# Two small transformer layers in one kernel: finer waits in attention, split output projections, a halved last slot, one transfer merged

### What does this kernel compute?

```python
def reference(x, ...):
    h = patches(x) @ W_proj.T + b_proj + pos_emb               # 16 images x 36 tokens, width 256
    h = layernorm(h + attn0(h))                                # 16 heads of 16, 4 key heads; silu MLP of 1024
    h = layernorm(h + ffn0(h))                                 # ternary weights, squared relu, low-rank part
    h = layernorm(h + attn1(h))                                # 16 heads, rotary, causal, out @ Wout
    return layernorm(h + moe(h))

# in both attentions
scores = jnp.einsum('bhqd,bhkd->bhqk', q, k) * SCALE           # masked causally
out = jnp.einsum('bhqk,bhkd->bhqd', jax.nn.softmax(scores), v)
# attn0 only: h = out @ W1.T; h = h * sigmoid(h); return h @ W2.T

# moe
top_idx, top_score = argmax(logits), sigmoid(max(logits))      # one of 8 experts a token
hmid = jax.nn.silu(xe @ g) * (xe @ u)                          # inner width 512
acc + hmid @ d                                                 # and a shared expert
```

### Which lines change?

- First transfer: the first two chunks of patches of the first half come in one transfer instead of two; eight warming matmuls instead of seven.
- `scores`: the mask matmuls of banks 0 and 1 wait for the first subtraction of the set before, those of banks 2 and 3 for the second.
- `values`: the loop over the four groups of `weights` is outermost, and each group waits for its own copy.
- The last set's normalization in the second layer is done in two halves, and `heads` waits for each.
- Output projections of the second half of the tokens (the first two chunks in the first layer, all in the second) are done by sets, 144 columns at a time.
- Last slot: the two VectorE passes, the transposes, the copy and the down matmuls go by halves of the inner width. `slot_tokens(1)` stands ahead of `slot_up(0)`.

```diff
-            for c in range(2):
-                sp.dma_start(pat_sb[:, c, cols(0)], patches[c, :, cols(0)]).then_inc(L["patches6" if c else "patches0"], 16)
-            for j in range(1, 3):
+            for j in range(3):
                 half_images(0, j)
...
             for s in range(SLOTS):
-                act.wait_ge(hmT_done, s + 1)
                 if s >= 2:
                     act.wait_ge(y_done, s - 1)
-                nc.scalar.activation(hmT[:, s % 2, :, :], bank(5).rearrange("p (c t) -> p c t", c=IC),
-                                     ACT.Copy).then_inc(hmT_out, 1)
+                n = IC // halves(s)
+                for part in range(halves(s)):
+                    act.wait_ge(hmT_done, s + part + 1)
+                    nc.scalar.activation(hmT[:, s % 2, part * n:(part + 1) * n, :],
+                                         bank(middle_bank(part))[:, 0:n * P].rearrange("p (c t) -> p c t", c=n),
+                                         ACT.Copy).then_inc(hmT_out, 1)
...
+                if n == 2 * SETS - 1:
+                    V.tensor_tensor(into[:, 0], o17[:, 0, :, 0:HD], whole[:, 0], ALU.mult).then_inc(o_half, 1)
+                    V.tensor_tensor(into[:, 1], o17[:, 1, :, 0:HD], whole[:, 1], ALU.mult).then_inc(o_norm, 1)
+                else:
+                    V.tensor_tensor(into, o17[:, :, :, 0:HD], whole, ALU.mult).then_inc(o_norm, 1)
...
-                V.scalar_tensor_tensor(h, h, 1.0, bank(1 + 2 * (s % 2)), ALU.add, ALU.mult).then_inc(gated, 1)
-                dve.wait_ge(gated, s + 1)
-                V.scalar_tensor_tensor(h, h, 0.5, bank(2 + 2 * (s % 2)), ALU.mult, ALU.mult).then_inc(mids_ready, 1)
+                for part in range(halves(s)):
+                    at = slice(part * INNER // halves(s), (part + 1) * INNER // halves(s))
+                    V.scalar_tensor_tensor(h[:, at], h[:, at], 1.0, bank(1 + 2 * (s % 2))[:, at], ALU.add,
+                                           ALU.mult).then_inc(gated, 1)
+                    dve.wait_ge(gated, s + part + 1)
+                    V.scalar_tensor_tensor(h[:, at], h[:, at], 0.5, bank(2 + 2 * (s % 2))[:, at], ALU.mult,
+                                           ALU.mult).then_inc(mids_ready, 1)
...
-            keep_warm(7, 0)
+            keep_warm(8, 0)
...
-                if n % SETS:
-                    pe.wait_ge(s_sub, 2 * n)
                 for g in range(4):
+                    if n % SETS and g % 2 == 0:
+                        pe.wait_ge(s_sub, 2 * n - 1 + g // 2)
...
-                pe.wait_ge(ring_free, max(ring[("p", n, 3)] + 1, values_at(n)))
                 pe.wait_ge(p_pad, 1)
                 if n:
                     pe.wait_ge(o_norm, n)
-                for r in range(2):
-                    for c in range(DC):
-                        for g in range(4):
+                pe.wait_ge(ring_free, max(ring[("p", n, 0)] + 1, values_at(n)))
+                for g in range(4):
+                    for r in range(2):
+                        for c in range(DC):
+                            if r and c and g < 3:
+                                pe.wait_ge(ring_free, ring[("p", n, g + 1)] + 1)
...
-            pe.wait_ge(ring_free, ring[("o", SETS - 1)] + 1)
-            for i in range(HC, 2 * HC):
+            pe.wait_ge(mid_ready, HC - 2)
+            for s in range(2, SETS):
+                pe.wait_ge(ring_free, ring[("o", s)] + 1)
+                for m in range(2):
+                    for k in range(DC):
+                        last = mm(ps[:, m, (s - 2) * 4 * SEQ:(s - 1) * 4 * SEQ], w1_sb[:, k, m * P:(m + 1) * P],
+                                  oT[:, k, s * 4 * SEQ:(s + 1) * 4 * SEQ], start=(k == 0), stop=(k == DC - 1))
+                    if s == SETS - 1:
+                        last.then_inc(up_done, 1)
+            for i in range(HC + 2, 2 * HC):
                 first_up(i)
...
-            pe.wait_ge(ring_free, ring[("o", 2 * SETS - 1)] + 1)
-            down(2, 1, wo_sb, oT, DC, lambda k: None)
+            for s in range(2, SETS):
+                pe.wait_ge(ring_free, ring[("o", SETS + s)] + 1)
+                of = slice((s - 2) * 4 * SEQ, (s - 1) * 4 * SEQ)
+                for m in range(DC):
+                    for k in range(DC):
+                        last = mm(ps[:, model(2, 1) + m, of], wo_sb[:, k, m * P:(m + 1) * P],
+                                  oT[:, k, s * 4 * SEQ:(s + 1) * 4 * SEQ], start=(k == 0), stop=(k == DC - 1))
+                    if s == SETS - 1:
+                        last.then_inc(down_done, 1)
...
             pe.wait_ge(base_ready, NT - 2)
+            slot_tokens(1)
             slot_up(0, 0)
             slot_up(0, 1)
             pe.wait_ge(base_ready, NT)
-            slot_tokens(1)
```

More of the change, by code:

```diff
@@ L209, in program @@
         L = {n: sem("in_" + n) for n in (
-            "patches0", "patches1", "patches2", "patches3", "patches4", "patches5", "patches6", "wp0", "wp1", "wp2",
+            "patches0", "patches1", "patches2", "patches3", "patches4", "patches5", "wp0", "wp1", "wp2",
             "wp3", "wp4", "wp5", "bias", "small", "consts", "qkv0",
@@ L235, in program @@
         o_norm = sem("o_norm")
+        o_half = sem("o_half")
         up_done = sem("up_done")
@@ L320, in xe_bank, with halves, middle_bank @@
             return (2, 4, 3)[t // 2]
+        def halves(s):
+            return 2 if s == SLOTS - 1 else 1
+        def middle_bank(part):
+            return 0 if part else 5
         def cols(H):
@@ L842, in scores_norm @@
                     dve.wait_ge(ring_full, ring[("o", n - 2)] + 1)
-                V.tensor_tensor(osb[:, n % 2, :, :].rearrange("p r (h d) -> p r h d", d=HD), o17[:, :, :, 0:HD],
-                                srec.rearrange("p (r h) -> p r h", r=2).unsqueeze(3).to_broadcast([P, 2, 16, HD]),
-                                ALU.mult).then_inc(o_norm, 1)
+                whole = srec.rearrange("p (r h) -> p r h", r=2).unsqueeze(3).to_broadcast([P, 2, 16, HD])
+                into = osb[:, n % 2, :, :].rearrange("p r (h d) -> p r h d", d=HD)
+                if n == 2 * SETS - 1:
[3 more added lines that the diff above has]
+                    V.tensor_tensor(into, o17[:, :, :, 0:HD], whole, ALU.mult).then_inc(o_norm, 1)
             def attention(layer):
@@ L1166, in embed @@
                 pe.wait_ge(L[f"wp{k}"], 16)
-                pe.wait_ge(L["patches6" if H == 0 and k == 1 else f"patches{3 * H + k // 2}"], 16)
+                pe.wait_ge(L[f"patches{3 * H + k // 2}"], 16)
                 last = mm(ps[:, 4 + 2 * H + m, 0:HALF], wp_sb[:, k, m * P:(m + 1) * P], pat_sb[:, k, cols(H)],
@@ L1283, in heads @@
             def heads(n):
-                pe.wait_ge(o_norm, n + 1)
                 into = bank(ring_place("o", n))
                 for r in range(2):
+                    if n == 2 * SETS - 1 and r == 0:
+                        pe.wait_ge(o_half, 1)
+                    else:
+                        pe.wait_ge(o_norm, n + 1)
                     for c in range(DC):
@@ L1621, in slot_middle @@
             def slot_middle(s):
-                pe.wait_ge(mids_ready, s + 1)
                 if s:
                     pe.wait_ge(hmT_out, s)
-                for c in range(IC):
-                    last = tr(bank(5)[:, c * P:(c + 1) * P], mids[:, s % 2, c * P:(c + 1) * P], ident)
-                last.then_inc(hmT_done, 1)
+                n = IC // halves(s)
+                for part in range(halves(s)):
+                    pe.wait_ge(mids_ready, s + part + 1)
+                    for c in range(n):
+                        at = (part * n + c) * P
+                        last = tr(bank(middle_bank(part))[:, c * P:(c + 1) * P], mids[:, s % 2, at:at + P], ident)
+                    last.then_inc(hmT_done, 1)
             def slot_down(s):
-                pe.wait_ge(hmT_out, s + 1)
                 if s:
@@ L1635, in slot_down @@
                 for k in range(IC):
+                    if k % (IC // halves(s)) == 0:
+                        pe.wait_ge(hmT_out, s + 1 + k // (IC // halves(s)))
                     begin = DOWN0 + k * D
```

### Where does the old version spend its time?

The page is one execution under the profiler, slowest core; times in us unless marked ns, Lnnn a source line. Parts: engine busy times, 40 slices in busy tenths (PEclk is TensorE's granted clock), DMA queues, the critical chain, the costliest instruction groups (busy, mean ns, idle before and its releaser), DMA issues.

```text
span 266.1 us, 5783 instructions
## 1 busy us (share of the span) xinstructions
PE 246.7 (93%) x2343; PEld 174.9 (66%) x2343; DVE 155.4 (58%) x344; ACT 94.3 (35%) x207; POOL 54.4 (20%) x79
## 2 busy tenths in 40 slices
PE   8999999999999999999988998999999899999970
PEld 4676787777777769986657777787677244444430
DVE  0147879946695477687779656765542334444442
ACT  1152675533200859802757343014100122222220
POOL 8000000010001047631000001210710373222233
PEclk9999999999999999999999999997999999999996
DMA  6960000039900410029500001995244241000000
GB/s 202 381 271 0 2 5 2 2 134 424 390 2 0 161 78 0 0 78 421 214 2 2 6 2 41 403 341 88 59 115 120 64 109 42 17 11 11 15 17 12
DMA packets 10137, 28.25 MB, mean 106 GB/s; under 512 B 2284, under 2 KB 7344, under 8 KB 8448
## 3 DMA queue, kind: packets, MB, share of 16 engines
q1 hardware_dynamic: 8048, 24.28, 25.5%
q0 software_dynamic: 1056, 2.23, 3.0%
q10 hardware_dynamic: 1008, 1.38, 1.5%
HBM read 25.06 MB, written 3.28 MB: 107 GB/s over the span
## 4 chain that ended last, share of the span: by engine, by line
PE 67%; DVE 15%; ACT 6%; issue 4%; DMA 3%; POOL 2%; SPq 1%; POOLq 1%; DVEq 0%
PE ps L1614 11%; PE ps L1345 7%; PE ps L1372 6%; PE ps L1529 5%; PE ps L1637 5%; PE ps L1261 4%; PE ps L1536 4%; PE ps L1202 4%; PE ps L1278 3%; DMA ex<-in_patches 3%; PE ps L1230 2%; DVE small L824 2%; DVE soft L832 2%; ACT late L567 2%; PE ps L1249 2%
## 5 line engine op out<-in xcount | busy, mean ns | idle before, releaser
L1614 PE MATMUL ps<-ex,soft 128*64 x64 | 30.4, 599 | 0.7 <-ACT soft L713 0.7
L1616 PE MATMUL ps<-ex,soft 128*64 128x512 f32 x64 | 30.4, 600 | 0.0
L1529 PE MATMUL ps<-hT,sh 128*128 128x288 f32 x64 | 18.1, 441 | 0.5 <-DVE big L1037 0.5
L1261 PE MATMUL ps<-cst,soft 128*128 128x128 f32 x128 | 17.6, 279 | 0.8 <-ACT ex L552 0.3
L1278 PE MATMUL ps<-ex,late 128*64 128x34 f32 x512 | 16.5, 225 | 1.5 <-ACT late L567 1.5
L1278 PEld LDWEIGHTS ps<-ex,late 128*64 128x64 f32 x512 | 15.6, 138 | 3.1 <-ACT late L567 2.4
L1153 DVE SCALAR_TENSOR_TENSOR big<-big,ps 128x512 f32<-128x512 f32 x8 | 5.5, 687 | 20.5 <-ACT big L720 20.5
L1372 PE MATMUL ps<-oT,w_sb 128*128 128x288 f32 x64 | 16.2, 409 | 0.7 <-ACT oT L572 0.5
L567 ACT ACTIVATE late<-ps 128x288 f32<-128x288 f32 x32 | 13.1, 410 | 9.9 <-PE ps L1261 9.4
L1614 PEld LDWEIGHTS ps<-ex,soft 128*64 128x64 f32 x64 | 8.0, 136 | 13.0 <-issue 12.1
L729 ACT ACTIVATE oT<-ps 128x512 f32<-128x512 f32 x8 | 4.8, 597 | 32.9 <-PE ps L1627 32.9
(11 more groups left out here) (204 smaller groups left out, 514.9 us busy)
## 6 DMA issues: line engine op xcount, KB each, us to landing
ex<-in_experts SPq DMA_DIRECT2D x8, 1536.0 KB, 10.8
w_sb<-in_w SPq DMA_DIRECT2D x2, 1024.0 KB, 6.7
sh<-in_shared SPq DMA_DIRECT2D x1, 1536.0 KB, 6.7
ex<-in_patches SPq DMA_DIRECT2D x5, 288.0 KB, 7.5
slot_in<-late SPq DMA_DIRECT2D x8, 128.5 KB, 13.6
soft<-slot_in SPq DMA_DIRECT2D x8, 128.5 KB, 2.4
sh<-in_w_fc SPq DMA_DIRECT2D x1, 1024.0 KB, 6.5
ex<-in_w_proj SPq DMA_DIRECT2D x1, 1024.0 KB, 7.1
```

The costliest lines, as they stand in the source:

```text
L1261: last = tr(into[:, j * P:(j + 1) * P], soft[:, n % 2, 2 * t:2 * t + 2, :].rearrange("p a b -> p (a b)"), ident)
L1529: last = mm(ps[:, up_bank(i, g), 0:HALF], sh[:, at + k * INNER + m * P:at + k * INNER + (m + 1) * P], hT[:, k, cols(H)], start=(k == 0), s ...
L1614: mm(into[0:PART, :], xsT[:, s % 2, k, 0:PART], ex[:, bass.ds(expert[s] * EW + begin, INNER)], start=(k == 0), stop=(k == DC - 1))
L1616: last = mm(into[PART:SLOT, :], xsT[:, s % 2, k, PART:SLOT], ex[:, s * EW + begin:s * EW + begin + INNER], start=(k == 0), stop=(k == DC - 1))
```

### How fast was the old version?

| what | before |
| --- | --- |
| time, median of 3 runs (lowest to highest) | 267.71 us (267.64 to 267.81) |
| the profiled execution's own time, its span | 267.94 us, 266.1 us |
| mean granted TensorE clock | 0.986 |
| busy: TensorE matmul, VectorE, ScalarE, GpSimd | 246.7, 155.4, 94.3, 54.4 us |
| chain that ended last: TensorE, VectorE, ScalarE, issue, DMA | 67%, 15%, 6%, 4%, 3% |
| TensorE idle before the second layer's output projection (L1345), for `oT` (L572) | 0.5 us |
| last slot's transposes (L1627), down matmuls (L1637, L1639) | 0.67 us, 257.17 to 259.14 us |

### Did it help?

Faster: a run takes 1.2% less time than it did.

The changed kernel takes 264.41 us (median of 4 runs, 263.33 to 265.74) against 267.76 us before (4 runs, 267.64 to 268.57): 0.9882 of the time, 95% interval 0.9837 to 0.9927, or 3.35 us less between the medians. The profiled execution took 263.39 us with a span of 261.6 us, so it shows more gain (4.5 us of span) than the median does. Single runs of one kernel scatter by 2 us and more here (2.4 us in the four of the changed kernel); the experiments look for the reason.

The account below looks back on a forecast made before the run. TensorE was taken to bound the kernel, busy 246.7 of 266.1 us, so only its short stalls could shrink. Terms summed to 3.25 us; 3.0 was taken off 267.7, giving 264.7 us, range 263.5 to 266.3.

Parts of the forecast that it names:

- Piecewise waits: Values and scores steps: waiting by pieces hides three weight-copy stalls, 1.2 us gained, and shortens the subtraction wait, 0.3 us.
- Split projections: Two output projections: the split hides each 0.5 us heads-copy stall, doubled weight loads cost half; 0.5 us gained in all.
- Last slot: Serial last slot: with halves, only half the transposes, copy and matmuls follow the passes; near 3.7 instead of 4.95 us, 1.2 gained.
- Normalization in halves: Last set's normalization in the second layer: doing it in two halves gains 0.15 us.
- Start: First patch transfers: one transfer issue less brings the later patches forward, grouped projection weights no earlier; 0.2 us gained.
- `slot_tokens(1)` moved ahead: Expert slots: slot 1's transposes leave the shadow of slot 0's tanh and stand before its matmuls; 0.3 us lost.

### Why was the prediction right in its total and wrong in its terms?

264.7 us was forecast and 264.41 measured. The main cause of the measured outcome is that TensorE's short stalls in the attention stages are gone: with the output projections split alone the kernel took 0.9954 of the time (1.2 us less by this ratio, 1.8 us between the medians), with the piecewise waits in scores and values alone 0.9949 (1.4 us less), and in the traces these two shorten the stretch from the first projection to the routing by 1.48 and 1.45 us of 157.43. The halved last slot adds 0.5 us. By such distances the parts add up to 1.48 + 1.45 + 0.18 + 0.50 - 0.22 = 3.39 us without the start, where the medians differ by 3.35. With everything but the new start the kernel took 0.9876 of the time, the full effect.

- Piecewise waits, forecast 1.2 us for values and 0.3 us for scores: right. Measured 1.45 us. Of the three values stalls the first gave only 0.23 us, as the next set's exponential then holds TensorE for 0.29 us, the others 0.57 and 0.4 us; the scores wait gave 0.25 us, in the second layer only.
- Split projections, forecast 0.5 us: the mechanism was right, the size off by a factor of three. The step that failed was "its matmuls of 144 columns load the same weights twice as often, so I estimate half of it lost". Nothing is lost: a record of 144 columns takes 0.122 us and one of 288 columns 0.242 us. The stall also had a tail which I had not counted: the eight records behind it took 2.22 us where eight at the steady pace take 1.94 us. So 0.74 us went in each layer, not the idle 0.5 us. The Trainium skill, "TensorE: Matmul & The Clock Gate", section "LDWEIGHTS (loading the stationary operand)", gives about P / 1.2 ns for P columns of weights, which would be 107 ns for 128. By that rule, an estimate, a load just fits under a record of 144 columns. The trace agrees only in part: the loads begin every 122 ns and hold nothing up, but each load's own record lasts 190 ns, not 107.
- Last slot, forecast 1.2 us: measured 0.59 us up to the layernorm and 0.50 us at the end. The step that failed was "only half of the transposes, copy and matmuls after them". It took the first half's work as free. In the trace TensorE is still at the down matmuls of the slot before when the first half is ready (0.26 us late), and the 2 us of down matmuls can only begin behind the first copy, 2.30 us after the first pass instead of 2.89. Another 0.1 us goes as GpSimd has to finish issuing the store of the slot before.
- Normalization in halves, forecast 0.15 us: in the changed kernel the last set's heads transposes come 3.80 us after the token-major transposes of the first half (158.13 to 161.93 us) instead of 3.98 (161.68 to 165.66), which is 0.18 us. It was not run alone.
- Start, forecast 0.2 us: open. With the start alone the kernel took 0.9994 of the time (0.9961 to 1.0027), which holds 0.2 us as well as nothing. The 1.57 us between one trace of each kernel were mostly scatter: five traces with the old start reach the projections at 12.06 to 13.11 us.
- `slot_tokens(1)` moved ahead, forecast 0.3 us lost: with all but the start the distance from routing to the first slot matmul grew from 35.52 to 35.74 us, 0.22 us lost, and nothing is won, because ScalarE still copies those tokens behind slot 0's tanh: TensorE waits 1.1 us there instead of 0.7, and slot 1's matmuls come 4.7 us behind slot 0's, as before.

So the total came out right by luck, as two errors nearly cancelled: 1.0 us too little for the projections, 0.7 us too much for the last slot.

### What carries over to other kernels?

A stall of TensorE cost its idle time and the slower matmuls behind it (0.49 and 0.24 us here), so a matmul group that waits for the last piece of a copy is worth splitting by pieces, as long as the shorter matmuls keep their pace. Splitting the last item of a pipeline gains only what the next engine can start early: look at what that engine does at that moment, and at how much of the longest step stands behind the first half. Compare distances between the same marks in several traces before a difference of one pair of traces is given a cause.

### What did the runs show of the hardware that was not expected?

The granted clock of TensorE falls once to 0.5 (1.2 GHz) in the routing stage, but its onset moves: over the traces of eight kernels with the same work there it came 10.9 to 13.0 us after the first routing matmul in seven, and after 16.8 us in the one with only the merged first transfer (each taken from the mean clock of the stretch in which it falls). The falls with the new start alone and before came while TensorE ran short matmuls and transposes, the one with the merged transfer after it had been idle for about 2 us. The clock stayed low for 3.4 us in six traces and for 6.8 us in the two with the earliest onset. From the first routing matmul to the first matmul of the expert slots the kernel took 1.0 to 1.2 us longer with the early, long falls, at most 0.25 us longer with onsets from 11.9 to 13.0 us, and 1.6 us longer with the late one. With the new start alone ten runs lie at two levels 1.7 us apart. That this fall makes the levels is read from the traces and from the mean clock of single runs, and not tested by removing it. The Trainium skill, "TensorE: Matmul & The Clock Gate", section "Part 1: The HAM clock gate", says that the monitor behind this clock runs freely and isn't reset by a kernel's start, so that the same kernel meets it in another phase from run to run. The moving onset agrees, though no kernel was profiled twice here.

The opening also varies: the first projection matmul came between 12.06 and 13.11 us in five traces of kernels whose start is the same. In three traces with the new start it came between 11.54 and 12.72 us, so the two overlap.
